# One block of the program for eight images in place of one block for each, in a two-layer convolution kernel

**Trace summary.** How to read it: one execution, slowest core, us unless ns; L and a number is a source line. 1 busy time by engine, 2 the same in 40 slices (tenths; PEclk the granted TensorE clock), 3 DMA queues, 4 the chain that set the end, 5 groups by cost and what they waited for, 6 DMA issues and landing times. The chain is left out here.

```text
span 3884.3 us, 88072 instructions
## 1 busy us (share of the span) xinstructions
PE 3596.2 (93%) x37302; PEld 2574.6 (66%) x37302; DVE 2486.5 (64%) x4111; ACT 1732.1 (45%) x2722; POOL 215.3 (6%) x1028
## 2 busy tenths in 40 slices
PE   3699989999899998999899998999989999999988
PEld 1394569745796468945598456974679545994557
DVE  5764588547884487734986468854778439771386
ACT  2551257413682147711575126731367114861256
POOL 0000001000110001100010000100011000100002
PEclk9899999999999999999999999999999999999999
DMA  7886448865497546965389644885558744793434
GB/s 248 279 211 236 182 136 274 272 225 192 145 286 266 206 152 220 289 244 192 132 264 300 231 173 137 277 282 204 189 167 280 265 180 152 240 289 103 152 109 155
DMA packets 251828, 828.55 MB, mean 213 GB/s; under 512 B 31664, under 2 KB 35760, under 8 KB 211504
## 3 DMA queue, kind: packets, MB, share of 16 engines
q1 hardware_dynamic: 248880, 822.85, 63.0%
q10 hardware_dynamic: 2560, 0.08, 0.1%
HBM read 537.61 MB, written 285.21 MB: 212 GB/s over the span
## 5 line engine op out<-in xcount | busy, mean ns | idle before, releaser
L855 PE MATMUL banks<-image,arena 128*128 128x512 f16 (+1 forms) x6864 | 1346.7, 360 | 48.1 <-PEq L763 41.9
L855 PEld LDWEIGHTS banks<-image,arena 128*128 128x128 f16 x6864 | 678.5, 99 | 710.6 <-issue 51.2
L1052 DVE COPY image<-banks 128x512 f32<-128x512 f32 x120 | 87.7, 730 | 793.0 <-PE banks L855 793.0
L1001 ACT ACTIVATE image<-banks 128x512 f32<-128x512 f32 x120 | 89.2, 743 | 1122.9 <-PE banks L855 1122.9
L610 PE MATMUL banks<-dct_scaled,transposed 128*128 128x128 f32 x4096 | 542.6, 276 | 3.2 <-DVE image L649 3.2
L902 PE MATMUL banks<-transposed,idct_scaled 128*128 128x512 f32 x1024 | 520.2, 593 | 0.0
L610 PEld LDWEIGHTS banks<-dct_scaled,transposed 128*128 128x128 f32 x4096 | 498.4, 192 | 5.7 <-issue 5.7
L1014 ACT ACTIVATE transposed<-banks 128x512 f32<-128x512 f32 x512 | 303.3, 600 | 340.2 <-PE banks L887 340.2
L1159 DVE TENSOR_TENSOR arena<-image,arena 128x512 f16<-128x512 f32 x512 | 342.5, 689 | 162.9 <-ACT image L1026 162.4
L937 PE MATMUL banks<-taps_hi,arena 128*128 128x128 f16 (+2 forms) x4608 | 402.6, 217 | 40.4 <-POOL arena L1044 22.0
L944 PE MATMUL banks<-taps_hi,arena 64*128 64x128 f16 (+2 forms) x4608 | 399.1, 213 | 39.1 <-DVE stage L1171 26.7
(11 more groups left out here) (109 smaller groups left out, 4600.9 us busy)
## 6 DMA issues: line engine op xcount, KB each, us to landing
arena<-a_split SPq DMA_DIRECT2D x128, 1024.0 KB, 5.1
x_transposed<-transposed SPq DMA_DIRECT2D x512, 256.0 KB, 5.0
out<-stage SPq DMA_DIRECT2D x240, 512.0 KB, 7.5
image<-in_x SPq DMA_DIRECT2D x171, 512.0 KB
arena<-x_transposed SPq DMA_DIRECT2D x72, 1024.0 KB, 4.8
stage<-in_x SPq DMA_DIRECT2D x28, 2048.0 KB, 8.4
transposed<-in_x SPq DMA_DIRECT2D x28, 2048.0 KB, 8.4
stage<-x_transposed SPq DMA_DIRECT2D x56, 1024.0 KB, 4.8
```

Of the source, the lines that this page charges most:

```text
L855: last = nc.tensor.matmul(bank, a_ring[k % 2][:, c, w_part, o * P:(o + 1) * P], Z16[:, part, c, x_part, k, :], start=(c == 0 and w_part == ...
```

**Starting point.**

| | us |
|---|---|
| median of 3 runs | 3887.38 |
| lowest and highest | 3886.88, 3887.65 |
| the profiled execution's own time | 3886.16 |
| span of the profile | 3884.3 |
| TensorE busy in it | 3596.2 (93%) |
| VectorE busy | 2486.5 (64%) |
| ScalarE busy | 1732.1 (45%) |

**Task.**

```python
def _L0_conv_ref(x, weight):
    M = dct_matrix(16)
    Ahat = jnp.einsum('Ddc,kc->Ddk', weight, M)
    Xhat = jnp.einsum('Ndnc,kc->Ndnk', x, M)
    Chat = jnp.einsum('Ddk,Ndnk->NDnk', Ahat, Xhat)
    return jnp.einsum('NDnk,kc->NDnc', Chat, M)

def _L1_conv_ref(x, filters, bias):
    out = jax.lax.conv_general_dilated(x, filters, window_strides=(1, 1), padding='SAME',
                                       dimension_numbers=('NHWC', 'HWIO', 'NHWC'))
    return out + bias

def _gn(v, G=8, eps=1e-5):      # normalises each image over rows, columns and the 2 channels of a group
    ...

x = x + _L0_conv_ref(_gn(x), L0_conv_weight)
x = x + _L1_conv_ref(_gn(x), L1_conv_filters, L1_conv_bias)
```

**Change tried.** The functions that make one image's work for each engine are no longer registered in a block of their own. `image` returns them, and one block runs them image after image on each engine. The counts in `past` at the start of each image are worked out ahead. What stands between two images on an engine is then only the semaphore waits that were already in its program, and one that is new: SyncE waits for all of the next image's forward products (`f_product`) before it goes on to its second load of statistics, which writes where those products read. The diff is shown without its changes of indentation.

```diff
         def image(b, following, first):
 
-            with nc.Block() as block:
-                beside = Forward(F_BANKS, 2, True)
+            beside = Forward(F_BANKS, 2, True)
 
-                @block.sync
-                def _(sp):
+            def on_sync(sp):
                 if not first:
                     for r in range(STAGES):
                         reach(sp, stored[r], 0)
                 if following is not None:
                     load_unit(sp, x[following], 0)
                 if not first:
+                    reach(sp, f_product, 0)
                     for i in range(XT_UNITS):
                         reach(sp, xt_kept[i], 0)
                 if following is not None:
                     load_unit(sp, x[following], 1)
...
-                @block.tensor
-                def _(pe):
+            def on_tensor(pe):
...
-                @block.scalar
-                def _(act):
+            def on_scalar(act):
...
-                @block.gpsimd
-                def _(pool):
+            def on_gpsimd(pool):
...
-                @block.vector
-                def _(dve):
+            def on_vector(dve):
...
-            image_done(following is None)
+            return on_sync, on_tensor, on_scalar, on_vector, on_gpsimd
+
+        counts = []
         for b in range(B):
-            image(slice(b, b + 1), slice(b + 1, b + 2) if b + 1 < B else None, b == 0)
+            counts.append(dict(past))
+            image_done(b == B - 1)
+
+        def images():
+
+            for b in range(B):
+                past.update(counts[b])
+                yield image(slice(b, b + 1), slice(b + 1, b + 2) if b + 1 < B else None, b == 0)
+
+        with nc.Block() as block:
+            @block.sync
+            def _(sp):
+                for on_sync, _, _, _, _ in images():
+                    on_sync(sp)
+
+            @block.tensor
+            def _(pe):
+                for _, on_tensor, _, _, _ in images():
+                    on_tensor(pe)
...
         end_block()
```

More of the change, by code:

```diff
@@ new lines, in image, with store @@
+            beside = Forward(F_BANKS, 2, True)
+            def on_sync(sp):
+                if not first:
+                    for r in range(STAGES):
+                        reach(sp, stored[r], 0)
+                if following is not None:
+                    load_unit(sp, x[following], 0)
+                if not first:
+                    reach(sp, f_product, 0)
+                    for i in range(XT_UNITS):
+                        reach(sp, xt_kept[i], 0)
+                if following is not None:
+                    load_unit(sp, x[following], 1)
+                for k in range(2, C):
+                    reach(sp, m_product, k - 1)
+                    load_a(sp, k)
+                    if following is not None and k - 2 in STAT_AT and STAT_AT[k - 2] + 2 < UNITS:
+                        reach(sp, x_dve, GROUPS * (STAT_AT[k - 2] + 1))
+                        load_unit(sp, x[following], STAT_AT[k - 2] + 2)
+                if following is not None:
+                    reach(sp, x_dve, GROUPS * UNITS)
+                restage(sp, 0)
+                restage(sp, 1)
+                reach(sp, m_product, C + 1)
+                for j in range(2, NB):
+                    if j >= QUADS:
+                        reach(sp, b_sum, GB * (j - QUADS + 1))
+                    restage(sp, j)
+                def store(n, w0, w1):
+                    phase = n % PHASES
+                    reach(sp, c_out, n + 1)
+                    dst = out[b, :, w0:w1, :].rearrange("b (i r) w k -> i (b r) (w k)", r=CHUNKS)\
+                        [:, ROWS * phase:ROWS * (phase + 1), :]
+                    src = out_stage[:, n % STAGES, 0:2 * (w1 - w0) * C].rearrange("p (r w) -> p r w", r=2)
+                    sp.dma_start(dst, src).then_inc(stored[n % STAGES], 16)
+                kept = 0
+                for j, w0, w1, _ in regions():
+                    for phase in range(PHASES):
+                        n = PHASES * j + phase
+                        if following is not None and n in LOAD_AT:
+                            if LOAD_AT[n] == 0:
+                                reach(sp, c_lo, GB)
+                                load_groups(sp, x[following], 0, GB, x_half)
+                                reach(sp, c_lo, 8)
+                                load_groups(sp, x[following], GB, 8, x_in[0])
+                            else:
+                                reach(sp, c_lo, 8 * (LOAD_AT[n] + 1))
+                                load_natural(sp, x[following], LOAD_AT[n], x_in)
+                        store(n, w0, w1)
+                        if following is not None and n in A_FREE:
+                            reach(sp, c_product, n + 1)
+                            load_a(sp, A_FREE.index(n))
+                        if following is not None and n + 1 < STEPS:
+                            while GB * kept + GB <= forward_groups(n).stop:
+                                keep(sp, kept)
+                                kept += 1
+                if following is not None:
+                    while kept < NB:
+                        keep(sp, kept)
+                        kept += 1
+                else:
+                    for r in range(STAGES):
+                        reach(sp, stored[r], 16 * SLOT_STORES[r])
@@ new lines, in m_bank, with m_copy, m_products, b_transpose @@
+            def m_bank(k, o, part):
+                if k == C - 1:
+                    at = o % 2 * BANK // 2
+                    return ps[:, CHUNKS + (2 if part == LATE else 0) + o // 2, at:at + BANK // 2]
+                return ps[:, CHUNKS * (k % 2) + o, part.start * TW:part.stop * TW]
+            def m_copy(k, o, part):
+                src = m_bank(k, o, part).rearrange("p (g u n) -> p g u n", u=US, n=UW)
+                return Zm[:, part, :, o // 2, k, o % 2, :], src
+            def on_tensor(pe):
+                def m_products(k, part):
+                    for o in range(CHUNKS):
+                        if following is not None and k == C - 2:
+                            if o == 1:
+                                reach(pe, m_act, C - 2)
+                                reach(pe, m_dve, C - 2)
+                                x_means_pe(pe)
+                            if o == 2:
+                                x_variances_pe(pe)
+                        bank = m_bank(k, o, part).rearrange("p (g n) -> p g n", n=TW)
+                        for c in range(CHUNKS):
+                            for w_part, x_part in ((0, 0), (0, 1), (1, 0)):
+                                last = nc.tensor.matmul(bank, a_ring[k % 2][:, c, w_part, o * P:(o + 1) * P],
+                                                        Z16[:, part, c, x_part, k, :],
+                                                        start=(c == 0 and w_part == 0 and x_part == 0),
+                                                        stop=(c == CHUNKS - 1 and w_part == 1))
+                    return last
+                for k in range(C):
+                    if k >= 2:
+                        reach(pe, a_in[k % 2], A_LOADED * (k // 2))
+                        reach(pe, m_act, k - 1)
+                        reach(pe, m_dve, k - 1)
+                    elif not first:
+                        reach(pe, a_in[k], 0)
+                    if k == 0 and not first:
+                        reach(pe, c_out, 0)
+                        reach(pe, f_lo, -(NG // 2))
+                        m_products(k, EARLY)
+                        reach(pe, f_lo, 0)
+                        m_products(k, LATE).then_inc(m_product, 1)
+                    elif k == C - 1:
+                        m_products(k, EARLY).then_inc(m_product, 1)
+                        if following is not None:
+                            reach(pe, x_dve, X_DONE)
+                        m_products(k, LATE).then_inc(m_product, 1)
+                    else:
+                        m_products(k, WHOLE).then_inc(m_product, 1)
+                def b_transpose(g):
+                    if g >= AHEAD:
+                        reach(pe, b_copied, g - AHEAD + 1)
+                    for u in range(US):
+                        last = nc.tensor.transpose(ps[:, g % AHEAD, u * P:(u + 1) * P], Zx[:, g, u, :], cst["ident"])
+                    last.then_inc(b_transposed, 1)
+                reach(pe, m_act, C)
+                reach(pe, m_dve, C)
+                for g in range(AHEAD):
+                    b_transpose(g)
+                reach(pe, m_act, C + 1)
+                reach(pe, m_dve, C + 1)
+                for g in range(NG):
+                    if AHEAD <= g + 2 < NG:
+                        b_transpose(g + 2)
+                    reach(pe, b_copied, g + 1)
+                    if g >= 4:
+                        reach(pe, b_sum, g - 3)
+                    nc.tensor.matmul(ps[:, AHEAD + g % 4, :], idct_s[:, :], xt[:, g % XTS, :],
```

(218 more changed lines are left out.)

418 lines of the change are left out of this document (120 added, 298 removed).

**Outcome.** The edit saved 0.95% of the run time.

The changed kernel takes 3850.99 us, the median of 4 runs (3845.93 to 3853.84), against 3887.52 us before: 36.5 us less, ratio 0.9905 with a 95% interval of 0.9888 to 0.9922. The forecast was 3832 us with a range that ended at 3848. The profiled execution took 3853.07 us, its span is 3851.2 us, and the mean granted clock is 0.977, where it was 0.973.

The account below looks back on a forecast made before the run. The prediction took TensorE to set the time at the image boundaries. Idle of 41.9 us and 16 us of slow clock go, 3 us come back: 55 us less than 3887.4, so 3832 us, range 3822 to 3848.

Parts of the forecast that it names:

- What bounds the kernel at the boundary: At the seven image boundaries TensorE sets the time; its idle of 6.0 us each, 41.9 us in all, goes.
- The clock: Behind each boundary some 30 products ran slow at granted clock 0.55; without the idle 7 x 2.3 = 16 us go.
- What comes back: At six boundaries the third term's weights queue behind statistics loads; TensorE waits 0.5 us each, 3 us in all.

Follow-up runs that it names:

- the kernel without waits: The changed kernel with SyncE's second statistics load (2 MB) issued behind the third term's weights instead of ahead of them: 3834.05 us, ratio 0.9854.
- the repeat of the same kernel: The changed kernel run again with nothing altered, beside the kernel before: 3849.68 us, ratio 0.9894.

**Why the gain came, and why it was almost 20 us smaller than forecast.**

**The main cause.** At each of seven boundaries between images TensorE stood idle for 6.0 us (41.9 in all) at the end of a block, where all engines meet, and then ran its first products at half the clock (14.2 us in all). In one block it runs on. That is worth 56 us, and 18 of them are given back by a new wait: 13.6 us for weights that come too late, and 4.3 us at half the clock behind those waits. That leaves 38 us, of which 36.5 show in the median. With the second statistics load issued behind these weights, and nothing else changed, both went and the kernel took 3834.05 us, where the changed kernel took 3849.68 to 3850.99 and the kernel before 3887 to 3892.

**What bounds the kernel at the boundary: right.** The prediction said that TensorE sets the time there and that all 41.9 us of idle time go, since the first half of the next image's first term covers the 1.5 us in which VectorE finishes. The changed kernel has no idle time left there: TensorE starts the new image at 740.1, VectorE's last low half (the second f16 part of the image's values) ends at 741.6, and the second half of the term wants it at about 745. The wait that the change adds to SyncE, for the forward products, cost nothing at the first boundary: those products ended at 740.3, and the load behind it was issued at 749.05, held until then by the stores of the transposed rows.

**Whom the meeting waited for.** The prediction spoke of the meeting as one thing. The runs take it apart. Without any block end between images, and with the loads in the order that takes 3834.05 us, a single wait of TensorE for SyncE to have issued the old image's transfers brought the time back to 3886.24 us; a wait for VectorE, ScalarE and GpSimd in its place cost 10 us (3844.50). It was SyncE, busy for some 5 us more with issuing eight stores while the DMA engines were 0.96 busy, that TensorE waited for. For the engines' draining and the barrier themselves there is little left: TensorE was idle for 36.1 us with the wait for SyncE alone and for 41.9 us with the whole meeting, 0.8 us a boundary more.

**The clock: right, and 2 us too large.** The prediction took 2.3 us for each boundary at half the clock, 16 us in all, from the granted clock of 0.55 and the mean time of a product behind the first boundary. The products with the weight were busy for 1346.7 us before and 1332.5 us in the kernel without waits, 14.2 us less. The granted clock there is one of two levels, 0.50 (1.2 GHz) or 1.00 (2.4 GHz). It was 0.50 behind all seven boundaries at which TensorE had stood for 5 to 8 us, and stayed at 1.00 behind seven pauses of 1.4 us. The Trainium skill, TensorE: Matmul & The Clock Gate, section Part 1: The HAM clock gate, tells of the same two states and that idleness throttles the array. The changed kernel's trace agrees: 0.50 for products behind the wait of 3.79 us, 1.00 at the boundaries, where TensorE no longer waits.

**What comes back: the step that failed.** The prediction named the mechanism, weights of the third term queued behind the statistics loads, but sized what it gives back at 0.5 us a boundary, 3 us in all. It measured 18 us: 13.6 us of waits and 4.3 us at half the clock behind two of them. The estimate took the first boundary for all six. It put the landing 21 to 22 us after TensorE's start on the new image (759 to 760 against 738.3). The third term began 22.0 us after that start at the first boundary, where the wait was 1.03 us, so there it was nearly right, and 22.8 to 24.8 us after it at the other five, with waits of 1.82 to 3.79 us. Nor did the estimate price a wait beyond its length: behind the waits of 2.26 and 3.79 us the clock fell again, and the products were busy for 4.3 us more than in the kernel without waits. Why the weights landed later at some boundaries than at others stays open. The second statistics load was issued 9.0, 10.6 and 7.9 us after TensorE's start at the first three, and the waits were 1.03, 2.26 and 2.77 us, so its time of issue alone doesn't order them. With 18 in place of 3 the sum of the prediction would have been 3847.5 us, 3.5 us below the measured median.

**Queue or bandwidth: the queue for about one half.** With the weights moved to ScalarE's queue, both statistics loads left ahead, TensorE waited 7.1 us instead of 13.6 and the time was 3843.74 us. The Trainium skill, DMA: Bandwidth & Descriptors, section Queues, rings and completion order, says that each DMA engine consumes a row's descriptors in ring order and goes round-robin between rows. That agrees with the half that went. The half that stayed is put down here to sharing the engines, 0.99 busy for most of that time, with the statistics loads; this is argued, not shown by itself, and at the third boundary the engines were only 0.43 busy in the last 3 us before the landing. What is shown is that with one 2 MB load fewer ahead of the weights no wait was left.

**Does the order of loads help by itself?** In the kernel with a block for each image, the second statistics load moved behind the weights gave 0.9997 of the time (0.9986 to 1.0007). There the meeting held TensorE for 6 us while the DMA engines went on with their backlog, and no product waited for those weights. The order began to matter when the 6 us went.

**What stays open.** Some 5 us of the 33.1 between the two profiles lie outside the boundaries and the stage behind them. The first product with the weight starts 1.5 us later (287.7 against 286.1), and the rest is in pauses of about 1 us with no visible cause (TensorE waited 4.5 us in five such places in the convolution, 0.4 us in one place before). Between the last product of the weight stage and the last one ahead of the next image (the stretches of all images together, worked out from the records of the traces) passed 2205.7 us before, 2210.5 us after, and 2212.6 us in the kernel with a block for each image and the other order of loads. So the single block is not shown to be their cause. No run tested it.

**What to carry to other kernels.**

At a point where all engines meet, ask which engine comes last; here it was the one that only issues transfers, and a meeting that cost 6 us was mostly a wait for SyncE, held up by full DMA engines. Before such a slack is taken away, list what it covered: every load whose lead is measured from the start of the new stage gets that much less time. A load that is needed next goes ahead of one that is needed later, and its time of landing is taken from a stretch in which the engines are as full as they will be, at more than one boundary.

**What the runs showed of the hardware that was not expected.**

- A wait of about 2 us can cost nearly twice its length. Behind the 2.26 us wait the products still ran at 0.50 over the 3 us from 1215.5 to 1218.5, but behind one of 2.77 us, at the third boundary, the clock was 1.00. In the repeat of the same kernel the clock stayed at 1.00 behind a wait of 2.33 us and fell behind 2.94 and 3.31 us, and with the weights on ScalarE's queue it fell behind 2.13 us. So whether a pause of this length costs extra was not the same each time.
- Issuing is not free when the engines are full: at the first boundary eight stores of 256 KB held SyncE for 7.50 us in the changed kernel and for 8.36 us in the run in which TensorE waited for it, about 1 us each, where the shortest such issue in the changed kernel took 0.30 us.
- A load of 1 MB on a queue that had no other load took 11.2 us (the median of seven) while two loads of 2 MB on the other queue were under way, twice the 5.6 us median of the other loads of weights.
